# The 102nd greatest of 1024 values: one list of 1024, or two sorted lists of 512 joined by minima

## What was changed

The 1024 columns of z are paired, column n with column n + 512, into `zw[:, 0:512]`, the greater of each pair, and `zw[:, 512:1024]`, the lesser. The greater list gets 13 rounds of `max` and `match_replace` and the lesser 7, each over 512 columns; the two alternate as long as both last, 38 passes in all in place of 25. If i of the 102 greatest values are in the lesser list, 102 - i are in the greater; so the 102nd value is the maximum, over the split, of the smaller of the two list entries at the ends of it. `l0_hidden` takes 51 minima of the greater list's late entries with the lesser list's reversed, and one maximum over them and the entry of the split with none of the lesser. The sorted lists stay in two buffers in place of two alternating rows of 8. The passes are dealt out anew: 10, 12, 12 and 4 in groups 2, 3, 0 and 1; the first 12 of tile 1 stand in the start-up.

```diff
--- before.py
+++ after.py
@@ -50,14 +50,20 @@
 MISC = 11
 Y_STEPS = 4
 N_SOFT = 3
-N_TOP = 2 * ROUNDS
+PAIR_ROUNDS = (TOPK // 2 + 7) // 8
+TOP_ORDER = []
+for _m in range(2 * ROUNDS - 1):
+    TOP_ORDER += [(_list, _m) for _list, _rounds in enumerate((ROUNDS, PAIR_ROUNDS)) if _m < 2 * _rounds - 1]
+TOP_SKIP = (TOPK - 1 - TOPK // 2) // 8 - 1
+TOP_PASSES = len(TOP_ORDER)
+N_TOP = TOP_PASSES + 3
 LUT_PARTS = ((0, KD * INTER), (KD * INTER, KD * INTER), (2 * KD * INTER, KI * D))
 
 F_PARTS = ((P, 0, 0, 3 * P, 0), (P, 1, 0, 2 * P, 3), (LAST, 1, 2 * P, P, KI - 1))
 V_F = 2 * len(F_PARTS)
 
-TOP_OF = {2: (0, 7), 3: (7, 15), 0: (15, 23), 1: (23, N_TOP - 1)}
-TOP_FIRST = 8
+TOP_OF = {2: (0, 10), 3: (10, 22), 0: (22, 34), 1: (34, TOP_PASSES)}
+TOP_FIRST = 12
 TOP0_AT = 27
 Z_BANKS = (7, 4)
 
@@ -149,7 +155,7 @@
         xn_b = sb("xn_b", [P, D])
         xnT = sb("xnT", [P, D])
         x_part = sb("x_part", [P, 2, D], F16)
-        top8 = sb("top8", [P, 2, 8])
+        tops = [sb("top_greater", [P, 8 * (ROUNDS - TOP_SKIP)]), sb("top_lesser", [P, 8 * PAIR_ROUNDS])]
         thr = sb("thr", [P, 1])
         norm = sb("norm", [P, D])
         x1 = sb("x1", [P, 2, D])
@@ -302,6 +308,7 @@
         z_mm = sem("z_mm")
         z_sb = sem("z_sb")
         z_top = sem("z_top")
+        z_pair = sem("z_pair")
         z_hid = sem("z_hid")
         z_hT = sem("z_hT")
         z_hc = sem("z_hc")
@@ -1050,29 +1057,42 @@
                     reached(dve, z_mm, j, 2, c + 1)
                     stt(z[:, c * 512:(c + 1) * 512], bank[:, Z_BANKS[c], :], z_scale, b_syn[:, c * 512:(c + 1) * 512], ALU.mult, ALU.add).then_inc(z_sb, 1)
 
+            def l0_pairs(j):
+
+                reached(dve, z_hT, j, 1, 0)
+                reached(dve, z_sb, j, 2, 2)
+                for n, op in enumerate((ALU.max, ALU.min)):
+                    apart(dve)
+                    tt(zw[:, n * 512:(n + 1) * 512], z[:, 0:512], z[:, 512:1024], op).then_inc(z_pair, 1)
+
             def l0_top(j, steps):
 
                 for n in steps:
-                    r, strike = n // 2, n % 2
-                    if n == 0:
-                        reached(dve, z_sb, j, 2, 2)
+                    which, m = TOP_ORDER[n]
+                    half = zw[:, which * 512:(which + 1) * 512]
+                    r = max(0, m // 2 - TOP_SKIP) if which == 0 else m // 2
+                    top = tops[which][:, 8 * r:8 * r + 8]
+                    if m == 0:
+                        reached(dve, z_pair, j, 2, which + 1)
+                        reached(dve, z_top, j, N_TOP, 0)
                     else:
-                        reached(dve, z_top, j, N_TOP, n)
-                    src = z if r == 0 else zw
-                    if strike:
-                        if n == 1:
-                            reached(dve, z_hT, j, 1, 0)
-                        apart(dve)
-                        dve.match_replace(out=zw, in_to_replace=top8[:, r % 2, :], in_values=src, imm_value=LOW).then_inc(z_top, 1)
+                        reached(dve, z_top, j, N_TOP, TOP_ORDER.index((which, m - 1)) + 1)
+                    apart(dve)
+                    if m % 2:
+                        dve.match_replace(out=half, in_to_replace=top, in_values=half, imm_value=LOW).then_inc(z_top, 1)
                     else:
-                        apart(dve)
-                        dve.max(out=top8[:, r % 2, :], in_=src).then_inc(z_top, 1)
+                        dve.max(out=top, in_=half).then_inc(z_top, 1)
 
             def l0_hidden(j):
 
-                reached(dve, z_top, j, N_TOP, N_TOP - 1)
-                k = TOPK - 8 * (ROUNDS - 1) - 1
-                ts(thr[:], top8[:, (ROUNDS - 1) % 2, k:k + 1], 0.0, None, ALU.max).then_inc(z_top, 1)
+                greater, lesser = tops
+                n, k = TOPK // 2, TOPK - 8 * TOP_SKIP
+                reached(dve, z_top, j, N_TOP, TOP_PASSES)
+                tt(greater[:, k - 1 - n:k - 1], greater[:, k - 1 - n:k - 1], lesser[:, n - 1::-1], ALU.min).then_inc(z_top, 1)
+                reached(dve, z_top, j, N_TOP, TOP_PASSES + 1)
+                dve.tensor_reduce(thr[:], greater[:, k - 1 - n:k], AX.X, ALU.max).then_inc(z_top, 1)
+                reached(dve, z_top, j, N_TOP, TOP_PASSES + 2)
+                ts(thr[:], thr[:], 0.0, None, ALU.max).then_inc(z_top, 1)
                 reached(dve, z_top, j, N_TOP, N_TOP)
                 stt(zw, z, thr[:, 0:1], z, ALU.is_ge, ALU.mult).then_inc(z_hid, 1)
 
@@ -1252,6 +1272,7 @@
                         ts(b_syn[:], b_syn[:], h_up, None, ALU.mult).then_inc(v_hs, 1)
                         dve.wait_ge(v_hs, 9)
                         l0_zsb(0)
+                        l0_pairs(0)
                     if s == 1:
 
                         for q in range(4 * e, 4 * e + 4):
@@ -1279,9 +1300,9 @@
                     dve.wait_ge(c_lut, 3 * n + c + 1)
                     tt(lut_f16[n][:, 1, lo:hi], bank[:, 3 * n + c, 0:hi - lo], lut_f16[n][:, 0, lo:hi], ALU.subtract).then_inc(v_lutlow, 1)
 
-            for n in range(N_TOP - 1):
+            for n in range(2 * ROUNDS - 1):
                 one_hot(LUT + n)
-                l0_top(0, [n])
+                l0_top(0, range(n * TOP_PASSES // (2 * ROUNDS - 1), (n + 1) * TOP_PASSES // (2 * ROUNDS - 1)))
                 if n in (3, LUT + 2):
                     lut_low(n // LUT)
                 if n == LUT // 2:
@@ -1308,7 +1329,7 @@
                     dve.reciprocal(sum_up, sum_down).then_inc(v_scale, 1)
                     dve.wait_ge(v_scale, 10)
                     tt(down_scale, down_scale, sum_up, ALU.mult).then_inc(v_scale, 1)
-            one_hot(*range(LUT + N_TOP - 1, LUT + TOP0_AT))
+            one_hot(*range(LUT + 2 * ROUNDS - 1, LUT + TOP0_AT))
             w_low(0)
             l0_hidden(0)
 
@@ -1316,16 +1337,17 @@
             l0_hlow(0)
             w_low(1)
             l0_zsb(1)
+            l0_pairs(1)
             for part in range(3):
                 one_hot(LUT + TOP0_AT + 2 + part)
                 l0_norm(0, part)
                 if part == 0:
                     w_low(2)
-                l0_top(1, range(2 * part, 2 * part + 2))
+                l0_top(1, range(3 * part, 3 * part + 3))
             l0_norm(0, 3)
             w_low(3)
             x_low(0)
-            l0_top(1, range(6, TOP_FIRST))
+            l0_top(1, range(9, TOP_FIRST))
 
             def renew(i, states, done):
 
@@ -1377,6 +1399,7 @@
                     j, top = 1, list(range(TOP_FIRST, TOP_OF[3][1]))
                 if g == 2 and tile2:
                     l0_zsb(i + 2)
+                    l0_pairs(i + 2)
                 if g == 2 and tile1:
                     l0_norm(i + 1, 0)
                 if g == 2:
@@ -1426,9 +1449,9 @@
 
                 if nxt and g not in (0, 3):
                     next_rope()
-                    some(1)
+                    some(2)
                 if g == 0:
-                    some(1)
+                    some(2)
                 if now:
                     unit(dve, p_su, i, g)
                     s = s_qk[:, g * 256:(g + 1) * 256]
@@ -1443,12 +1466,12 @@
                     reached(dve, c_cs, i, GROUPS, GROUPS)
                     renew(i + 1, [s_qk[:], csum[:]], reset_qk)
                 if nxt and g in (0, 3):
-                    some(1)
+                    some(2)
                     next_rope()
                 if g == 2 and tile1:
                     l0_norm(i + 1, 1)
                 if g >= 0:
-                    some(2)
+                    some(3)
                 if prv:
                     unit(dve, p_s2, i, g - 1)
                     s = s_v[:, 2 * p1:2 * p1 + 2, :]
```

## What the kernel has to compute

```python
z = x_flat @ ternary_quant(W_syn).T + b_syn          # 2048 x 1024
k = max(1, int(N * (1.0 - TARGET_SPARSITY)))         # N = 1024, k = 102
topv, _ = jax.lax.top_k(z, k)
thresh = topv[:, -1:]
hidden = jnp.where(z >= thresh, jax.nn.relu(z), 0.0)
out = hidden @ ternary_quant(W_out).T + b_out
```

## The kernel as it stood

| | before |
|---|---|
| median of 3 runs | 1467.77 us (1467.28 to 1469.29) |
| profiled execution, its own time | 1468.31 us |
| span of the profile | 1466.5 us |
| PE busy | 1369.3 us (93%) |
| DVE busy | 1258.3 us (86%), 1894 instructions |
| ACT busy | 626.4 us (43%) |
| POOL busy | 722.0 us (49%) |
| MAX8 and MATCH_REPLACE8 on DVE | 253.9 and 231.9 us |
| mean granted TensorE clock | 0.981 of full |

### Its profile

One profiled execution on the slowest core, in us unless ns is written; L12 is line 12 of the kernel. 1 busy time (PEld: TensorE's weight loads), 2 busy tenths in 40 slices (PEclk: granted clock), 3 DMA queues, 4 the chain that ended last, 5 costly groups with the idle time before them and its releaser, 6 DMA issues.

```text
span 1466.5 us, 30446 instructions
## 1 busy us (share of the span) xinstructions
PE 1369.3 (93%) x10444; PEld 998.6 (68%) x10444; DVE 1258.3 (86%) x1894; ACT 626.4 (43%) x1887; POOL 722.0 (49%) x821
## 2 busy tenths in 40 slices
PE   3777589999999999999999999999999999999996
PEld 2332266777777777777777777777777777777775
DVE  8999898989898989899898999898989989896441
ACT  2144734443434444434444444444444444444352
POOL 2001636464545646555546454554656555636454
PEclk9999789999999999999999999999999999999998
DMA  9141000000000000000000000000000000000000
GB/s 329 49 141 64 7 1 9 1 13 1 4 7 4 7 4 7 4 7 0 11 0 11 0 7 4 4 7 4 7 4 7 0 11 0 7 1 4 2 4 4
DMA packets 20305, 27.70 MB, mean 19 GB/s; under 512 B 2277, under 2 KB 18329, under 8 KB 19242
## 3 DMA queue, kind: packets, MB, share of 16 engines
q1 hardware_dynamic: 20266, 27.20, 5.4%
HBM read 23.00 MB, written 4.19 MB: 19 GB/s over the span
## 4 chain that ended last, share of the span: by engine, by line
PE 71%; DVE 15%; issue 6%; POOL 4%; ACT 2%; DMA 1%; POOLq 0%; DVEq 0%; SPq 0%; ACTq 0%
PE bank L496 63%; PE bank L650 3%; DVE zbuf L1066 2%; DVE top L1069 2%; PE bank L755 2%; POOL arena L1625 1%; DVE arena L1355 1%; DVE arena L1188 1%; ACT arena L845 1%; DVE norm L1098 1%; PE bank L519 1%; DVE w_f L1150 1%; PE bank L669 1%; PE bank L674 1%; POOL norm L1529 1%
## 5 line engine op out<-in xcount | busy, mean ns | idle before, releaser
L496 PE MATMUL bank<-arena 128*128 128x128 f32 (+3 forms) x3072 | 397.1, 284 | 3.0 <-ACT arena L845 3.0
L845 ACT ACTIVATE arena<-bank 128x512 f32<-128x512 f32 (+3 forms) x400 | 229.6, 610 | 391.0 <-PE bank L755 307.0
L496 PEld LDWEIGHTS bank<-arena 128*128 128x128 f32 (+2 forms) x3072 | 328.9, 182 | 52.1 <-issue 28.5
L496 PE MATMUL bank<-w_f,x_f 128*128 128x512 f16 x1536 | 358.3, 382 | 3.6 <-ACT arena L845 3.5
L1069 DVE MAX8 top<-zbuf 128x8 f32<-128x1024 f32 x208 | 253.9, 1221 | 9.6 <-DVE zbuf L1066 2.3
L496 PEld LDWEIGHTS bank<-w_f,x_f 128*128 128x128 f16 x1536 | 141.9, 99 | 171.9 <-issue 14.4
L1066 DVE MATCH_REPLACE8 zbuf<-top,zbuf 128x1024 f32<-128x1024 f32 x192 | 231.9, 1208 | 1.0 <-issue 0.3
L1613 POOL TENSOR_TENSOR arena<-arena 128x512 f32<-128x512 f32 x64 | 81.5, 1273 | 243.4 <-DVE arena L1355 242.9
L1595 POOL TENSOR_SCALAR small<-small 128x4 f32<-128x4 f32 x64 | 12.3, 193 | 268.6 <-ACT arena L984 268.6
L1394 DVE RECIPROCAL arena<-csum 128x256 f32<-128x256 f32 x64 | 111.3, 1739 | 0.0
L1354 DVE TENSOR_TENSOR arena<-bank,rope_now 128x1024 f32<-128x1024 f32 x64 | 77.4, 1209 | 28.7 <-PE bank L496 27.8
(11 more groups left out here) (216 smaller groups left out, 2414.6 us busy)
## 6 DMA issues: line engine op xcount, KB each, us to landing
wo<-in_u SPq DMA_DIRECT2D x4, 512.0 KB, 5.9
x_in<-in_u SPq DMA_DIRECT2D x16, 128.0 KB, 2.0
w_f<-in_wqT SPq DMA_DIRECT2D x2, 1024.0 KB, 6.0
w_f<-in_wvT SPq DMA_DIRECT2D x2, 1024.0 KB, 5.8
xy_scratch<-wo SPq DMA_DIRECT2D x4, 512.0 KB, 10.6
wo<-in_woT SPq DMA_DIRECT2D x1, 2048.0 KB, 8.3
xy_in<-xy_scratch SPq DMA_DIRECT2D x16, 128.0 KB, 2.0
result<-x_in SPq DMA_DIRECT2D x16, 128.0 KB, 1.7
```

The lines of the kernel that those rows point to most:

```text
L496: return pe.matmul(o, lhsT, rhs, start=start, stop=stop)
L845: return act.activation(o, i_, ACT.Copy, scale=scale)
```

## Measured

Change in run time: +1.9%.

The changed kernel took 1495.97 us (median of 4 runs, 1494.92 to 1497.37) against 1468.53 us for the kernel before in the same measurement: ratio 1.0188, 95% interval 1.017 to 1.0206. Forecast were 1464.5 us, from 1460.5 to 1468.5.

A forecast was written before the change was run, and what follows sets the result against it. The prediction took TensorE to bound most of the run, VectorE counting only in the start-up. Savings there of 2.6 and 1.7 us, less about 1 us for waits, gave some 3.3 us: 1464.5 us, from 1460.5 to 1468.5.

The forecast's parts named there:

- The work saved: VectorE's top-value passes: 31.4 us before, 28.7 after, 2.6 us less for one tile, some 42 us in 16 tiles.
- In the steady stretches I expect nothing: Steady tiles: no change in time, as VectorE already keeps ahead with 420.9 us busy in 465 and gets lighter.
- TensorE's idle time: Two steady stretches: TensorE idles 3.92 us in 1065, so shorter VectorE work can give back no more than about that.
- The way to the other side: Groups 2 and 1: pairing and join make TensorE wait 0.5 us in 14 steady tiles, 7 us lost; slower, chance 0.13.
- Start-up, 3.3 us gained: Start-up path: tile 0 saves 2.6 us, tile 1 1.7 us, waits take back about 1 of 4.3 us.

## Looking back

### Why the prediction was wrong

Forecast were 1464.5 us, measured 1495.97, against 1468.53 for the kernel before. The cause of the slowdown: VectorE does less work after the change, but two new pieces of it stand in front of operations that TensorE waits for in every tile. The two pairing operations stand between the copy of z and the norm's first step, which has to read PSUM bank 3 before TensorE may write it. With them moved behind that step, and nothing else changed, the kernel took 1475.86 us instead of 1495.97. The join (51 minima, a maximum) stands in front of the hidden values that TensorE transposes. Without it, the pairing left where it was, the kernel took 1485.81 us. With both edits it took 1465.10 us, and the period of a tile was 78.91 us, that of the kernel before (78.94; changed kernel 80.91).

- **The work saved: right for a pass, too high in all.** The prediction had 0.67 us for a pass over 512 elements and some 42 us less VectorE work in all. A pass measured 673 to 687 ns. Added up by the same groups, passes, value loads, pairing and join fell from 501.7 to 476.4 us, by 25 us. The term most mis-sized is the join: its minima and its maximum took 16.0 us in 16 tiles (796 and 206 ns each), for an estimate of 6.4. The pairing took 24.5 us, for 21.6. VectorE's busy time, in which overlapping instructions count once, fell by 37.4 us.
- **"In the steady stretches I expect nothing": the step that failed.** It put the steady tiles at no change from load alone: VectorE was busy 420.9 of 465 us, so it keeps ahead and gets lighter. That says nothing of the order inside a tile. The saving lay in groups 3 and 0, where 12 passes of half the width replace 8 and VectorE afterwards only waited longer for TensorE (at the masked product 72.6 us in all, before 27.7). The additions lay in groups 2 and 1, right on the hand-overs. The steady tiles lost 27.6 us.
- **TensorE's idle time: a bound on the gain, and none on a loss.** That it idled 3.92 us in 1065 bounds what can be gained, and the prediction used it rightly for that. It gives no slack against a loss, and against that the prediction had only the load of VectorE. Putting the pairing alone into the kernel before cost 1.35 us for each tile, all that it adds in front of the norm. The sign was in the trace before: TensorE's weight loads started 0.09 us after the norm and 0.12 us after the hidden values, in a profile that showed the matmuls as one unbroken stretch.
- **The way to the other side: right in kind, and undersized.** The prediction named both additions, the pairing in group 2 and the join in group 1, and gave the case 0.5 us for each tile, 1471.5 us and a small chance (0.13). It tied the pairing to the masked product; what was late was the norm one step earlier, by its hold on PSUM bank 3. Measured in the period of a tile were 1.42 us for the pairing and 0.66 us for the join, each taken out of the changed kernel alone.
- **Start-up, 3.3 us gained: not seen.** The prediction had VectorE's passes for the first two tiles on the path there (for the passes of the second tile its own prices give 16.9 us after the change, and not its 17.1). VectorE was busy 207.70 of the first 235 us, before 211.32, yet the second tile was reached at 229.7 us against 228.5, with a mean granted TensorE clock of 0.88 there against 0.91. The three kernels with one or both of the edits above, whose start-up has the same passes, reached it at 227.7 to 229.0. The start-up code of the kernel before gave 228.5, and 231.2 where only the loop had the pairing put in, so a gain of 3.3 us is neither shown nor ruled out. The kernel without the join and with the pairing moved ended 3.7 us below the kernel before. Its profiled execution was 3.0 us shorter by its span, of which 0.8 us came before the second tile, 0.4 us in the periods and 1.8 us behind the last tile's start (131.1 us, before 132.9), so it does not bear out the 3.3 us of the start-up. What shortened the end is open; it was 131.1 us too with the pairing moved alone.

### What to carry to other kernels

When work is threaded between the operations that feed a busy engine, ask of each new operation which hand-over it stands in front of, and measure the gap from the producer's end to the consumer's first instruction, its weight load, in the trace before. Here gaps of 0.09 and 0.12 us meant little slack, though the consumer showed no idle time: of 1.35 us added in front of the one, 1.34 reached the matmul, and of 0.85 us in front of the other 0.66. A reader of a PSUM bank that the next matmul writes is such a hand-over as much as a producer of data. What an operation costs then is most or all of its length times the number of tiles, and here moving it one place further on returned all of it.

### What the hardware showed beyond that

**The visible wait understates the loss.** TensorE's wait on the norm was 1.08 us for each tile in the kernel before with the pairing put in, and the period rose by 1.35 us. The rows of the changed kernel show where most of the difference lies. The ends of matmuls in the profile are modelled, and in the kernel before each of the two matmuls began 0.16 and 0.17 us before the record of the block ahead of it ended (778.45 against 775.85 + 2.76 = 778.61, and 783.78 against 783.95). After the change the profile shows waits of 0.50 and 1.17 us, and the matmuls begin 0.66 and 1.34 us later than they did, just these 0.16 and 0.17 us more. So the loss is read from start to start of the matmuls and not from the wait.

**A 51-element operation took 4.07 us.** In the start-up of the changed kernel, two operations of VectorE with both inputs in SBUF ran as long as a GpSimd operation beside them (rows of VectorE, then of GpSimd):

```profile
140.08 4.07 DVE L1091 TENSOR_TENSOR top_greater<-top_greater,top_lesser 128x51 f32<-128x51 f32 x1
...
154.76 5.16 DVE L1066 TENSOR_TENSOR zbuf<-zbuf 128x512 f32<-128x512 f32 x2
...
139.46 4.61 POOL L1579 TENSOR_TENSOR w_f<-w_f 128x2048 f16<-128x2048 f32 x1 [6.79 <-ACT w_f L852]
154.84 4.53 POOL L1579 TENSOR_TENSOR w_f<-w_f 128x2048 f16<-128x2048 f32 x1 [10.76 <-ACT w_f L852]
```

The minima end at 144.15 us, GpSimd at 144.07; the pairing ends 0.55 us after GpSimd at 159.37. In steady tiles the same operations took 0.55 us and, for the pair, 1.29. The Trainium skill, page "SBUF — State Buffer", section "Who interferes with whom", has a VectorE instruction with two SBUF inputs contend with a GpSimd instruction that reads SBUF, over a pair of ports that it calls an exclusive lock. Both rows agree: VectorE's operation ended only once GpSimd's had. By the same section an instruction with at most one SBUF input, outside the two-port modes, is not held; the trace agrees for `MAX8` and `MATCH_REPLACE8`, of which the longest took 698 ns; one at 171.26 us took its usual 0.68 us beside a GpSimd operation that ran from 171.01 to 175.07.

The change did not bring these stalls, it moved them. In the kernel before, the same GpSimd operations held others, as this one beside a GpSimd operation from 151.74 to 155.81 us; it took 0.55 us elsewhere:

```profile
153.12 3.10 DVE L1188 TENSOR_SCALAR arena<-arena 128x1536 f16<-128x1536 bf16 x1
```

The two stalls of the changed kernel cost VectorE 7.4 us over the usual lengths. The two of the kernel before, the one shown and one in a pair of the same operation that took 4.90 us where 1.07 is usual, cost 6.4 us.

**The price of a pass.** From 1024 to 512 elements MAX8 fell from 1221 to 687 ns, 1.04 ns for an element and 153 ns fixed. Two passes on different lists follow each other at 0.60 us (timeline after):

```profile
750.42 0.68 DVE L1084 MAX8 top_greater<-zbuf 128x8 f32<-128x512 f32 x1
751.02 0.68 DVE L1084 MAX8 top_lesser<-zbuf 128x8 f32<-128x512 f32 x1
```

and two on the same list, where the second needs the first, at 0.82 us:

```profile
707.51 0.68 DVE L1082 MATCH_REPLACE8 zbuf<-top_greater,zbuf 128x512 f32<-128x512 f32 x1
708.33 0.69 DVE L1084 MAX8 top_greater<-zbuf 128x8 f32<-128x512 f32 x1
```

The Trainium skill, page "Perfetto Trace Analysis", section "Optimizing Scalar/DVE Operations", puts VectorE's overhead on SBUF at about 60 ns for an instruction, and the profiled latency at about twice that, as its second half overlaps with the next instruction. The spacing agrees: 0.60 us less 512 times 1.04 ns is 66 ns. The 153 ns in the duration are somewhat more than twice that.
